# Zero-padded operands so that every matmul of y, of the attention output and of the first feed-forward product spans 128 rows

**Profile.** One profiled execution on the slowest core, in us unless ns is written; L12 is line 12 of the kernel. 1 busy time (PEld: TensorE's weight loads), 2 busy tenths in 40 slices (PEclk: granted clock), 3 DMA queues, 4 the chain that ended last, 5 costly groups with the idle time before them and its releaser, 6 DMA issues.

```text
span 1163.1 us, 8701 instructions
## 1 busy us (share of the span) xinstructions
PE 854.2 (73%) x2891; PEld 414.7 (36%) x2891; DVE 702.1 (60%) x1239; ACT 315.6 (27%) x792; POOL 120.8 (10%) x98
## 2 busy tenths in 40 slices
PE   0485728798996578989986688879975879953555
PEld 0131213343332334543333344443324445630332
DVE  3378473336996872538986773468968613259353
ACT  1000025501102466302004374212014663011233
POOL 3000003401000142001000141010000330010000
PEclk9997868899998796598997798889987895565555
DMA  9794400632470006023650005233710000100000
GB/s 343 229 294 139 135 0 1 190 125 95 142 254 28 1 1 190 21 90 122 217 194 14 1 11 186 85 123 113 249 67 0 1 1 18 51 2 0 1 0 14
DMA packets 39303, 108.95 MB, mean 94 GB/s; under 512 B 5636, under 2 KB 14924, under 8 KB 39244
## 3 DMA queue, kind: packets, MB, share of 16 engines
q1 hardware_dynamic: 25212, 90.23, 23.5%
q10 hardware_dynamic: 14032, 18.02, 4.8%
HBM read 100.37 MB, written 7.86 MB: 93 GB/s over the span
## 4 chain that ended last, share of the span: by engine, by line
PE 41%; DVE 32%; DMA 11%; ACT 10%; issue 5%; POOL 1%; SPq 0%; ACTq 0%; DVEq 0%; POOLq 0%
DVE arena L1090 12%; PE px L405 10%; DMA ring<-pool_dram 7%; DVE ring L1072 5%; PE pb L526 3%; PE pb L525 3%; PE pb L524 3%; PE pa L502 3%; ACT arena L799 2%; PE px L423 2%; PE pc L588 2%; PE pb L473 1%; PE pc L633 1%; PE pc L606 1%; PE pb L490 1%
## 5 line engine op out<-in xcount | busy, mean ns | idle before, releaser
L405 PE MATMUL px<-ring,wsym 128*96 128x512 f32 (+1 forms) x592 | 281.3, 627 | 69.9 <-DVE ring L1072 67.1
L1072 DVE TENSOR_TENSOR ring<-rep,ring 128x1024 f32<-128x1024 f32 x144 | 172.9, 1222 | 49.9 <-DMA ring<-pool_dram 48.4
L1090 DVE SCALAR_TENSOR_TENSOR arena<-arena,cols 128x1024 f32<-128x1024 f32 (+1 forms) x160 | 188.0, 1175 | 3.5
L405 PEld LDWEIGHTS px<-ring,wsym 128*96 128x96 f32 (+1 forms) x592 | 98.2, 172 | 234.0 <-issue 183.4
L1131 DVE TENSOR_TENSOR arena<-pa,k_tri 128x256 f32<-128x256 f32 x64 | 27.0, 422 | 120.9 <-PE pa L502 120.8
L1435 POOL TENSOR_TENSOR arena<-arena 128x384 f32<-128x384 f32 x64 | 73.6, 1167 | 89.0 <-ACT arena L789 89.0
L423 PE MATMUL px<-arena,w_in 128*128 128x512 f32 (+1 forms) x64 | 45.9, 856 | 37.0 <-ACT arena L768 21.9
L870 ACT ACTIVATE arena<-arena,derived 128x1024 f32<-128x1024 f32 x12 | 14.9, 1240 | 186.0 <-DVE arena L1090 186.0
L1409 POOL COPY arena<-arena 128x1024 f32<-128x1024 f32 (+1 forms) x8 | 15.3, 1938 | 435.4 <-PE px L423 435.4
L473 PE MATMUL pb<-w_dt,arena 128*128 128x384 f32 x128 | 56.0, 519 | 3.6 <-ACT arena L789 3.5
L588 PE MATMUL pc<-arena,w_c 128*96 128x512 f32 x48 | 31.5, 791 | 31.1 <-ACT arena L870 31.1
(11 more groups left out here) (208 smaller groups left out, 1139.9 us busy)
## 6 DMA issues: line engine op xcount, KB each, us to landing
ring<-pool_dram SPq DMA_DIRECT2D x144, 512.0 KB, 4.9
rep<-pool_dram SPq DMA_DIRECT2D x12, 512.0 KB, 5.4
pool_dram<-pooled SPq DMA_DIRECT2D x24, 128.0 KB, 2.5
y_dram<-arena ACTq DMA_DIRECT2D x32, 96.0 KB
arena<-y_dram ACTq DMA_DIRECT2D x8, 384.0 KB, 4.0
rep<-pool_dram SPq DMA_DIRECT2D x8, 256.0 KB, 8.7
x<-x_dram SPq DMA_DIRECT2D x4, 384.0 KB, 3.8
ring<-pool_dram SPq DMA_DIRECT2D x4, 384.0 KB
```

The source lines that it names most:

```text
L405: last = mm(px[0:C, cs], wsym[0:k, t * C:(t + 1) * C], slot(n)[0:k, cs], start=(t == 0), stop=(t == NPAIR - 1), skip_group_check=True)
L1072: v.tensor_tensor(slot(n, k), first, slot(n, k), mul).then_inc(ev["pair_pp"], 1)
L1090: ins = v.scalar_tensor_tensor(img(acc), src, w, img(acc), mul, add)
```

**Starting point.**

| | before |
|---|---|
| median of 3 runs | 1161.93 us |
| the profiled execution | 1164.92 us |
| its span in the profile | 1163.1 us |
| TensorE busy | 854.2 us (73%) |
| VectorE busy | 702.1 us (60%) |
| ScalarE busy | 315.6 us (27%) |
| GpSimd busy | 120.8 us (10%) |
| granted TensorE clock, mean | 0.816 of full |
| chain that ended last | PE 41%, DVE 32%, DMA 11%, ACT 10%, issue 5%, POOL 1% |

**Task.**

```python
x = x + _L0_conv_ref(_gn(x), ...)      # 3x3 mean, then all products of two channels times a weight
x = x + _L1_conv_ref(_gn(x), ...)      # in-projection, 3x3 conv, selective scan in 4 directions, conv block, gate
t = _to_tokens(x)                      # 1024 tokens of 96
t = t + _L2_attn_ref(_ln_t(t), ...)    # linear attention (no softmax)
t = t + _L2_ffn_ref(_ln_t(t), ...)     # 96 -> 384 -> 96, operands in fp8
t = t + _L3_attn_ref(_ln_t(t), ...)
t = t + _L3_ffn_ref(_ln_t(t), ...)
x = _from_tokens(t, x)

# the scan of layer 1
dlt = jax.nn.softplus(dlt)
phi = jnp.exp(-jnp.cumsum(dlt[..., None] * A, axis=3))
h = phi * jnp.cumsum(dbx / (phi + 1e-12), axis=3)
y = jnp.einsum('bkdln,bknl->bkdl', h, c) + Ds
```

**Modification.** T_c becomes two full tiles, one for each turn (row-wise and column-wise directions), with zeros in the other turn's 64 partitions, so that the carried-state matmul runs over 128 rows against the whole of HS. The two gram matmuls of a step become one of 128 rows and 256 columns, against T_m, a tile in which GpSimd lays the 32 rows of one direction into the first 128 columns and those of the other into the next 128, the rest being zero; there are two such tiles for each turn, GpSimd clears them once per image (128x1024) and makes two copies of 32x128 per step, two steps ahead of the gram at most. The gram now alternates between two PSUM banks. XN, XNT, x8, the attention matrix and the first feed-forward weights get zeros up to 128 rows. The output of layer 1 is written in place over x0, and the load of the image after the next waits for the transposes that read it. The image's output is written in the tile wide. The orders of TensorE, ScalarE and VectorE are new strings.

```diff
--- before.py
+++ after.py
@@ -92,7 +92,7 @@
     ("k_id", (128, 128), F32), ("k_tri", (128, 256), F32), ("k_ds", (K, 128), F32), ("k_mark", (128, 2), F32), ("k_head", (C, C), F32),
 ]
 
-EVENTS = """setup_g setup_w setup_dma pair_dma0 pair_dma1 pair_dma2 pair_wt pair_wm wsym x_in out_dma setup xn_zero pad_zero pad2_zero pad0_zero
+EVENTS = """setup_g setup_w setup_dma pair_dma0 pair_dma1 pair_dma2 pair_wt pair_wm wsym x_in out_dma setup xn_zero tc_zero tm_zero t_m pad_zero pad2_zero pad0_zero
  g0_sum g0_mean g0_nm g0_sq g0_var g0_ve g0_rs g0_xn g1_sum g1_mean g1_nm g1_sq g1_var g1_ve g1_rs g1_xn
  pooled pool_out rep_in ring0 ring1 ring2 ring3 ring4 pair_pp pair_mm l0_out amax_in amax_tr ds_row hs_zero
  inproj in_copied conv xi_sig xi_done x_wh proj tb_nat tb_wh tc_sb
@@ -118,31 +118,31 @@
 
 ORDERS = {
     "pe":
...
     "act":
...
     "dve":
...
 }
 
 
@@ -173,7 +173,8 @@
              if not n.startswith(("pair", "w_1_", "w_2_", "r_", "w_ds"))}
         KC = {n: sb(n, [shape[0], shape[1]], dt) for n, shape, dt in CONSTS if n != "k_ds"}
         b2r = {2: sb("b2r2", [128, C]), 3: sb("b2r3", [128, C])}
-        w1q = {2: sb("w1q2", [C, HID], F8), 3: sb("w1q3", [C, HID], F8)}
+        w1f = {2: sb("w1q2", [128, HID // 4]), 3: sb("w1q3", [128, HID // 4])}
+        w1q = {i: w1f[i][:, :].bitcast(F8) for i in (2, 3)}
         w2q = {2: sb("w2q2", [128, 3 * C], F8), 3: sb("w2q3", [128, 3 * C], F8)}
         wsym = sb("wsym", [128, NPAIR * C])
         cols = W["cols"]
@@ -192,9 +193,7 @@
         ring = sb("ring", [128, NRING * L])
 
 
-        xb = sb("xb", [C, L])
-        W["w_ds"], KC["k_ds"] = xb[0:K, 0:E], xb[0:K, HL:HL + 128]
-        arena = sb("arena", [128, 25 * L])
+        arena = sb("arena", [128, 26 * L])
 
         def lay(engine, *streams):
 
@@ -242,11 +241,13 @@
         z = [rows(0), rows(1, 1, EB)]
         xi = [rows(2), rows(3, 1, EB)]
         xw = [rows(22), rows(21, 1, EB)]
-        T_b, T_c = rows(4), rows(5)
+        T_b, T_c = rows(4), (rows(5), rows(25))
         VT = rows(6, 6).rearrange("p (i d e) -> p i d e", i=TURNS, d=2)
         XB = rows(12, 4).rearrange("p (i e) -> p i e", i=TURNS)
         HS = rows(16, 1.5).rearrange("p (c e) -> p c e", c=NCH)
         GM = rows(17.5, 1).rearrange("p (i d l) -> p i d l", i=4, d=2)
+
+        T_m = [[rows(18.5, 1)[:, (2 * t + i) * 2 * CH:(2 * t + i + 1) * 2 * CH] for i in range(2)] for t in range(2)]
         DLT = rows(18.5, 1.5).rearrange("p (i d e) -> p i d e", i=4, d=2)
         Y34, Y34n = (rows(i, 1.5).rearrange("p (c e) -> p c e", c=NCH) for i in (20, 21.5))
         YS = rows(23, 1.5).rearrange("p (c e) -> p c e", c=NCH)
@@ -295,15 +296,18 @@
 
         C1 = C + 1
         XT = sb("XT", [128, NCH * C])[:, :].rearrange("p (c e) -> p c e", c=NCH)
-        XN = sb("XN", [128, NCH * C1])[:, :].rearrange("p (c e) -> p c e", c=NCH)
+        XN = sb("XN", [128, NCH * 128])[:, :].rearrange("p (c e) -> p c e", c=NCH)
         wide = sb("wide", [128, 3 * HL + 3 * L // 4])
-        XNT = wide[0:C1, 0:L]
+        XNT, image_out = wide[:, 0:L], wide[0:C, 0:L]
+        W["w_ds"], KC["k_ds"] = wide[0:K, 0:E], wide[0:K, HL:HL + 128]
         h16 = [wide[:, m * HL:(m + 1) * HL].bitcast(F16) for m in range(3)]
         h8 = [wide[:, 3 * HL + m * (L // 4):3 * HL + (m + 1) * (L // 4)].bitcast(F8) for m in range(3)]
         y16 = sb("y16", [128, NCH * C // 2])[:, :].bitcast(F16).rearrange("p (c e) -> p c e", c=NCH)
-        x8 = sb("x8", [C, L // 4])[:, :].bitcast(F8)
+        x8f = sb("x8", [128, L // 4])
+        x8 = x8f[:, :].bitcast(F8)
         small = sb("small", [128, 4 * C1])
         ga_sb, pv_sb, vk_sb, a_sb = (small[0:n, i * C1:i * C1 + m] for i, (n, m) in enumerate(((C1, C1), (C1, C), (C, C), (C1, C))))
+        a_full = small[:, 3 * C1:3 * C1 + C]
         m1_sb = {i: W[f"w_m{i}"] for i in (2, 3)}
         ln = sb("ln", [128, 96])
         ln_ve, ln_r, ln_t, ln_nb = (ln[:, 8 * i:8 * i + 8] for i in range(4))
@@ -369,7 +373,7 @@
             for s in range(1, NB):
                 spread(s)
                 if s + 1 < NB:
-                    sp.wait_ge(ev["l1_out"], s)
+                    sp.wait_ge(ev["xt"], 2 * s)
                     load(s + 1)
             sp.wait_ge(ev["out_dma"], NB * 16)
 
@@ -495,24 +499,23 @@
                 def gram(q):
 
                     turn, c = 1 - q // NCH, q % NCH
-                    if q:
-                        pe.wait_ge(ev["w_gm"], s * TURNS + q)
-                    for b in range(2):
-                        d = slice(Q * (2 * turn + b), Q * (2 * turn + b) + Q)
-                        last = mm(pa[:, b * HL:b * HL + CH], chunk(T_b[d, :], c), chunk(T_c[d, :], c), start=True, stop=True)
-                    last.then_inc(ev["w_g"], 1)
+                    pe.wait_ge(ev["t_m"], 2 * (s * TURNS + q + 1))
+                    if q >= 2:
+                        pe.wait_ge(ev["w_gm"], s * TURNS + q - 1)
+                    o = q % 2 * HL
+                    mm(pa[:, o:o + 2 * CH], chunk(T_b, c), T_m[turn][q % 2], start=True, stop=True).then_inc(ev["w_g"], 1)
 
                 gram(0)
+                if s == 0:
+                    pe.wait_ge(ev["tc_zero"], 2)
                 pe.wait_ge(ev["h_hs"], s * 14 + 14)
                 pe.wait_ge(ev["ds_red"], s + 1)
                 for q in range(TURNS):
                     turn, c = 1 - q // NCH, q % NCH
-                    d = slice(64 * turn, 64 * turn + 64)
                     if q + 1 < TURNS:
                         gram(q + 1)
                     yield "g"
-                    if q + 1 == TURNS:
-                        pe.wait_ge(ev["w_gm"], s * TURNS + TURNS)
+                    pe.wait_ge(ev["w_gm"], s * TURNS + q + 1)
                     if q >= 2:
 
                         done = q - 1
@@ -522,7 +525,7 @@
                     g, o = GM[:, q % 4, :, :], q % 2 * HL
                     y = pb[:, o:o + E]
                     mm(y, g[:, 0, :], VT[:, turn * NCH + c, 0, :], start=True, stop=False)
-                    mm(y, chunk(T_c[d, :], c), HS[d, c, :], start=False, stop=False)
+                    mm(y, chunk(T_c[turn], c), HS[:, c, :], start=False, stop=False)
                     mm(y, g[:, 1, :], VT[:, turn * NCH + c, 1, :], start=False, stop=True).then_inc(ev["w_y"], 1)
                     yield "wh" if turn else "nat"
                     if q == NCH - 1:
@@ -540,7 +543,7 @@
                     with pe.Fori(0, N) as n:
                         at = s * NT * N + j * N + n
                         pe.wait_ge(ev["s_sel"], at + 1)
-                        for p, t in ((pa, T_b), (pb, T_c)):
+                        for p, t in ((pa, T_b), (pb, T_c[d // 2])):
                             for h, cs in halves:
                                 last = mm(p[:, cs], s_pick, t[:, cs], start=True, stop=True)
                         last.then_inc(ev["s_bc"], 1)
@@ -603,17 +606,17 @@
                 yield "l23"
                 for c in range(NCH):
                     wait(ev["ln_n"], 16 * k + c + 1)
-                    mm(P23[0][0:C1, 0:C1], XN[:, c, :], XN[:, c, :], start=(c == 0), stop=(c == NCH - 1))\
+                    mm(P23[0][0:C1, 0:C1], XN[:, c, 0:C1], XN[:, c, 0:C1], start=(c == 0), stop=(c == NCH - 1))\
                         .then_inc(ev["ga"], 1)
                     if c % 2:
                         yield "l23"
                 for c in range(4, NCH):
-                    last = pe.transpose(chunk(P23[1][0:C1, :], c - 4), XN[:, c, :], KC["k_id"][:, :])
+                    last = pe.transpose(chunk(P23[1], c - 4), XN[:, c, :], KC["k_id"][:, :])
                 last.then_inc(ev["xn_tr"], 1)
                 yield "l23"
                 wait(ev["ga_sb"], k + 1)
                 for c in range(4):
-                    last = pe.transpose(chunk(P23[0][0:C1, :], c), XN[:, c, :], KC["k_id"][:, :])
+                    last = pe.transpose(chunk(P23[0], c), XN[:, c, :], KC["k_id"][:, :])
                 last.then_inc(ev["xn_tr"], 1)
                 wait(ev["xn_sb"], 2 * k + 1)
                 mm(P23[1][0:C1, 0:C], ga_sb, W[f"w_v{i}"][:, :], start=True, stop=True).then_inc(ev["pv"], 1)
@@ -630,7 +633,7 @@
                 wait(ev["ams"], k + 1)
                 wait(ev["xn_sb"], 2 * k + 2)
                 for c in range(NCH):
-                    last = mm(P23[c // 4][:, c % 4 * C:c % 4 * C + C], chunk(XNT, c), a_sb, start=True, stop=True)
+                    last = mm(P23[c // 4][:, c % 4 * C:c % 4 * C + C], chunk(XNT, c), a_full, start=True, stop=True)
                     if c % 4 == 3:
                         last.then_inc(ev["att"], 1)
                         yield "l23"
@@ -667,7 +670,7 @@
                 if s:
                     pe.wait_ge(ev["fin"], 2 * s)
                 for c in range(NCH):
-                    last = pe.transpose(P23[c // 4][:, c % 4 * C:c % 4 * C + C], chunk(xb, c), KC["k_id"][0:C, 0:C])
```

(83 more changed lines are left out.)

**Forecast.** TensorE was taken to set the end of the y stages, busy throughout but mostly at half clock. The terms 20 + 5 + 10 + 3 + 5 - 8 - 5 made 30 us less, 1132 us, with a range of 1095 to 1162 us.

**Effect.** The kernel now needs 5.4% less time.

The changed kernel takes 1098.8 us (median of 10 runs, 1089.9 to 1104.5) against 1162.7 us before (median of 10): a ratio of 0.946, 95% interval 0.942 to 0.950, 64 us less. The forecast was 30 us less.

What follows compares the result with a forecast made beforehand.

Steps and rivals of the forecast that it cites:

- 25 us in the fourth y stage: Fourth image, about 963 to 1023 us: 14 steps from 3.4 to 2.0 us save 20 us, woven layer-3 work 5.
- 10 in the second: Second image's y stage: 26 us run at half clock, and full clock there is worth 10 us.
- 3 in the first and third: Y stages of the first and third image: full clock saves about 3 us together.
- 5 in the tail: Tail: a better clock in attention and feed-forward, whose padding adds no columns, may give 5 us.
- 8 for a wider gram: Y steps: the single gram adds an estimated 0.2 us a step, 13 us over 64 steps, perhaps 8 on the path.
- 5 for later image loads: Loads of two images also wait for transposes, some 3 us each with their turn in the order, 5 in all.
- Idle rows lower the clock: Y stages: too few active rows, not idle time, likely cause clock 0.50; 128 rows should keep the clock up.
- The forecast's way to the other side: Clock stays at half, gram, copies and loads cost 0.4 us on 64 steps, about 1187 us; slower by over 2%: 0.09.
- a step of y at full clock: Y stages: a step at full clock takes 2.0 us, and the wider gram adds an estimated 0.2 us.
- The clock's own terms: Full clock in the y stages: 20 us plus 5 of woven work in the fourth, 10 second, 3 first and third.
- GpSimd's copies pace nothing: Two small GpSimd copies a step, 2.3 us a step even at 1.17 us each, run ahead.

**Why the prediction was right in direction and less than half the size.**

A y stage is the stretch of an image in which the scan's output is computed. It has 16 steps, and a step has the gram matmul (two narrow ones before), two value matmuls and the carried-state matmul. The forecast was 1132 us, 30 us less, from this sum: 25 us in the fourth y stage, 10 in the second, 3 in the first and third, 5 in the tail, less 8 for a wider gram and 5 for later image loads. Measured: 1098.8 us, 64 us less. Of these, the padding brings 50 with the orders of before (1114.5 us against 1164.8), the new orders the rest.

- **The main cause.** The y stages had TensorE at half clock and full of matmuls over 32 and 64 rows beside 128. Over 128 rows the clock stays up and the gaps where the row count changed are gone: the four y stages fell from 205.1 to 152.6 us, the half-clock time in them from about 104 to 14 us. With the changed kernel's gram and state matmuls put back to 64 rows, and nothing else, it took 1139.1 us. With all four matmuls of a step at 64 rows, which leaves no change of row count and so only the clock, it took 1143.0 us, and about 131 us of its y stages ran at half clock. So 117 us less at half clock were worth 44 us of the kernel's time; for the 90 us less of the change itself that makes an estimated 34 us. The gaps are seen in the spacing of the matmuls; how much of the kernel's time they cost by themselves is not measured.
- **Idle rows lower the clock: right.** The forecast read it from a stage at clock 1.00 with TensorE 77% busy beside one at 0.50 with TensorE full. That comparison alone didn't show it, as the stages differ in more than the rows. The run with every row count at 64 did: the same spacing of 0.325 us at full clock as with 128 rows, but stages at 0.60 to 0.73. The forecast's way to the other side, a clock that stays at half and 1187 us, fell with it. It is not a rule for each stage, though: with gram and state matmuls at 64 rows one y stage ran 43.8 us without leaving full clock. The Trainium skill, "TensorE: Matmul & The Clock Gate", Part 1, says that the gate follows how busy TensorE has been recently. By that rule the clock should have stayed up in the fourth y stage, where the profile shows TensorE busy for 61.9 of 62.5 us at 0.53; the trace doesn't bear it out if busy means the profile's share. Busy share alone doesn't tell.
- **The step that failed: a step of y at full clock.** It was taken as 2.0 us, as before, plus 0.2 us for the wider gram. Measured, it takes 1.41 us. The 0.2 us were right: with the same number of changes of the row count, a step with the wide gram takes 2.19 us and one with the two narrow grams, which run at the same time, 1.98. What the forecast put at nothing, without a reason, is the changes themselves: each change of the row count between neighbouring matmuls costs 0.2 us at full clock, and a step had four of them, 0.78 us. The three spacings between matmuls of 192 columns fell from 0.52 to 0.325 us. Over 64 steps the net 0.57 us make 37 us of TensorE time even with no change of clock, where the sum had 8 us more. With the orders of before the first and third y stage fell by 7.8 and 6.1 us, 14 where 3 were forecast, although they had been at full clock for most of their length; the second fell by 17.0 where 10 were forecast.
- **The clock's own terms: somewhat low.** The four stages had about 7, 31, 7 and 59 us at half clock before and 14 together after. The 90 us between are worth 45 us at most, where the sum had 38 for all that happens in the stages; it read the second stage as 26 us and gave the first and third 3 us together.
- **25 us in the fourth stage: near, by luck.** It fell by 25.9 us with the orders of before and by 23.5 with the new ones. But the sum left out the gaps and also that TensorE would wait again: with the new orders its busy time there fell by 29.8 us and its idle time rose by 6.3.
- **A change of rows is a change of mode.** The Trainium skill, "TensorEngine Tiling (Array Packing)", Key Properties, says that changing the tiling mode drains TensorE. The trace agrees: a matmul of 192 columns takes 0.52 us with a change on either side against 0.325 without.
- **The new orders had no term.** With the orders of before the padding gives 1114.5 us; with the new ones 1098.8, 15.7 us less. The orders alone, on the kernel before, give 1161.4 us against 1164.8, a ratio of 1.000 (0.993 to 1.007). In the profiles they take 13.6 us off outside the y stages without the padding and 16.8 with it; without it the y stages grow by 7.3 us, as the first and third lose their clock (0.64 and 0.70, were 0.92).
- **Five us in the tail: wrong.** From the transposes of the fourth image to the last copy the kernel takes 72.4 us before (1087.2 to 1159.6) and 72.1 after (1020.4 to 1092.5). The rows of the attention and feed-forward products bring nothing that can be told: with them back at 97 and 96 the time is 1101.5 us. The clock is 0.54 over this stretch in both kernels, and TensorE only half busy.
- **Later loads, 5 us: over-sized.** The loads of the third and fourth image start at 364.4 and 602.9 us, 1.6 and 1.0 us behind the output of layer 1 that they once waited for, 2.6 us in all at most.
- **GpSimd's copies pace nothing: right.** A copy takes 0.40 us in the mean, and GpSimd waited 113 us for the grams.
- **What ends last in the y stages now.** They have idle time again: TensorE is busy for 128.1 of 152.6 us, before for 197.0 of 205.1. In the timeline of the fourth stage it waits 3.7 us, until 932 us:

```profile
931.59 0.36 DVE L1150 TENSOR_TENSOR arena<-pb,arena 128x192 f32<-128x192 f32 x1 [4.68 <-DMA arena<-y_dram]
...
932.09 0.98 PE L527 MATMUL pb<-arena 128*128 128x192 f32 x2 [3.74 <-DVE arena L1150]
```

The second half of y adds the first half, which makes a round trip through memory. Over the whole span TensorE waited 1.8 us for this addition before and 12.8 us after: the round trip was mostly hidden while the matmuls were slow. Behind this wait the next matmuls start 0.64 us apart, at half clock.

**What to carry to other kernels.**

Where TensorE is full and its clock is low, look at the row counts: zero rows that bring a matmul from 64 to 128 cost no time of their own here and kept the clock at 2.4 GHz for all but 14 of 152.6 us. But two narrow matmuls on separate rows that run at the same time are worth keeping in mind: laying them into one of full width cost 0.2 us a step, and paid here since it took away two changes of the row count, 0.4 us. Order matmuls so that the row count changes seldom, since a change cost 0.2 us, more than half of a 192-column float32 matmul. And pad what is cheap first: with the carried state padded, zeroed once, and the grams left narrow, the kernel took 1104.0 us where the whole change gave 1098.8, without the copies on GpSimd.

**What the runs showed of the hardware.**

- Float32 matmuls of 192 columns follow each other in 0.325 us at full clock and 0.640 at half, at 64 rows and at 128 alike; with a different row count on one side 0.42 us, on both sides 0.52.
- Two matmuls of 32 rows and 128 columns on separate rows start 0.007 us apart and run at the same time: with a change of the row count on either side they take 0.420 us together, one of 64 rows and 256 columns with such changes 0.626. Without changes one of 256 columns takes 0.432.
- With TensorE 97 to 99% busy and row counts mixed or narrow, the granted clock was 0.53 and 0.67 in two stages, and 1.00 in a third, with gram and state matmuls at 64 rows and TensorE busy for 43.2 of 43.8 us; at 128 rows with TensorE 88% busy it was 1.00. Over all four y stages about 131 us were at half clock with every row count at 64, 104 in the kernel before, and 14 at 128 rows.
- Which y stage loses its clock depends on what is woven in between: the same narrow matmuls ran at 0.92, 0.71, 0.92, 0.53 in one order and at 0.64, 0.96, 0.70, 0.60 in another. How narrow rows and gaps add up to a lower clock in a mixed step was not taken apart; the one run without gaps shows that idle rows suffice. The padded rows hold zeros in one of the two operands, and the clock still stayed at 1.00 over the second stage.
